# First layer's sum recomputed in the second attention instead of stored, and source rows copied ahead of the exponential

**Profile.** The page is one execution under the profiler, slowest core; times in us unless marked ns, Lnnn a source line. Parts: engine busy times, 40 slices in busy tenths (PEclk is TensorE's granted clock), DMA queues, the critical chain, the costliest instruction groups (busy, mean ns, idle before and its releaser), DMA issues. The chain is left out here.

```text
span 7813.6 us, 129548 instructions
## 1 busy us (share of the span) xinstructions
PE 5671.0 (73%) x31653; PEld 4304.4 (55%) x31653; DVE 5021.6 (64%) x16749; ACT 3967.0 (51%) x8951; POOL 4129.7 (53%) x3964
## 2 busy tenths in 40 slices
PE   0038887887788888799963358888886666666688
PEld 0027666665677777655542246666664444444576
DVE  5865558999566666666666657777774444444566
ACT  4974545666333333334459955555554333333466
POOL 1027776776777777500000047777774888888100
PEclk7569999999999999999975579999998888888899
DMA  5876668999444444366679956666664444443899
GB/s 154 245 219 208 207 205 283 338 336 297 121 130 129 133 129 130 114 221 226 226 280 389 389 205 205 205 205 205 201 201 135 73 71 71 71 71 64 291 396 375
DMA packets 1064803, 1592.33 MB, mean 204 GB/s; under 512 B 217603, under 2 KB 669511, under 8 KB 1064562
## 3 DMA queue, kind: packets, MB, share of 16 engines
q1 hardware_dynamic: 762194, 971.51, 37.9%
q0 software_dynamic: 170464, 259.07, 15.0%
q10 hardware_dynamic: 132048, 360.64, 12.1%
HBM read 892.10 MB, written 696.62 MB: 203 GB/s over the span
## 5 line engine op out<-in xcount | busy, mean ns | idle before, releaser
L611 POOL DMA_INDIRECT f_l_rows<-f_h,f_l_end x2096 | 2015.1, 961 | 1967.3 <-DMA f_l_end<-kept_idx 1328.9
L611 POOL DMA_INDIRECT f_gcn_rows<-f_table,f_gcn_end x1048 | 1056.1, 1008 | 787.8 <-DMA f_gcn_end<-kept_idx 476.7
L2634 PE MATMUL f_gcn_total<-f_gcn_hot,f_gcn_rows 128*128 128x256 f32 (+1 forms) x2096 | 638.3, 448 | 233.0 <-DVE f_gcn_hot L2373 120.4
L604 POOL DMA_INDIRECT f_sum<-f_l_edges_sums,f_l_edges_target x392 | 626.9, 1599 | 147.6 <-issue 117.7
L2784 PE MATMUL f_l_sums<-f_l_message,f_l_hot 128*128 128x136 f32 x5240 | 660.7, 282 | 7.1 <-DVE f_l_hot L2373 5.8
L2784 PEld LDWEIGHTS f_l_sums<-f_l_message,f_l_hot 128*128 128x128 f32 x5240 | 636.0, 193 | 8.4 <-issue 8.1
L2634 PEld LDWEIGHTS f_gcn_total<-f_gcn_hot,f_gcn_rows 128*128 128x128 f32 x2096 | 380.9, 191 | 443.0 <-issue 129.4
L2583 DVE SCALAR_TENSOR_TENSOR f_gcn_y<-f_gcn_product,kept_dis,const_rows 128x128 f32<-128x128 f32 x1572 | 429.0, 341 | 292.5 <-PE f_gcn_product L2646 288.7
L2764 PE MATMUL f_l_kv<-const_matrices,f_l_rows_T 128*128 128x256 f32 x2096 | 567.6, 405 | 2.1 <-ACT f_l_rows_T L2799 2.1
L2807 ACT ACTIVATE f_l_query<-f_l_q 128x512 f32<-128x512 f32 x262 | 156.4, 597 | 753.6 <-PE f_l_q L2769 753.6
L2660 ACT ACTIVATE f_gcn_acc_T<-f_gcn_total 128x768 f32<-128x768 f32 x262 | 212.3, 810 | 619.3 <-PE f_gcn_total L2634 619.3
(11 more groups left out here) (251 smaller groups left out, 13841.8 us busy)
## 6 DMA issues: line engine op xcount, KB each, us to landing
f_gcn_own<-f_table SPq DMA_DIRECT2D x262, 384.0 KB, 5.3
f_table<-f_norm_out SPq DMA_DIRECT2D x131, 384.0 KB, 2.7
f_table<-f_gcn_result ACTq DMA_DIRECT2D x131, 384.0 KB
f_x<-f_gcn_result ACTq DMA_DIRECT2D x131, 384.0 KB
f_h<-f_gcn_normed ACTq DMA_DIRECT2D x131, 384.0 KB
f_l_own<-f_h SPq DMA_DIRECT2D x131, 384.0 KB
f_y<-f_l_y ACTq DMA_DIRECT2D x131, 384.0 KB
f_ffn_ys<-f_y SPq DMA_DIRECT2D x262, 192.0 KB
```

Of the source, the lines that this page charges most:

```text
L604: pool.indirect_dma_start(accumulator, bass.IndirectOffsetOnAxis(ap=st["target"][:, s, lane:lane + 1], axis=0), st["sums"][:, s % 2, lane, ...
L611: pool.indirect_dma_start(rows[:, lane, :], None, table, bass.IndirectOffsetOnAxis(ap=numbers[:, lane:lane + 1], axis=0)).then_inc(done, 16)
L2634: last = nc.tensor.matmul(total[s % 2][:, b, low - b * THIRD:high - b * THIRD], rows[:, s, lane, :], hot[:, s % 2, HOT_AT[lane]:HOT_AT[lan ...
```

**Old kernel.**

| what | value |
|---|---|
| time, median of 3 runs | 7820.76 us (7805.39 to 7821.87) |
| the profiled execution: its own time | 7815.83 us |
| the profiled execution: its span | 7813.6 us |
| mean granted TensorE clock | 0.89 |
| TensorE busy | 5671.0 us (73%) |
| VectorE busy | 5021.6 us (64%) |
| GpSimd busy | 4129.7 us (53%) |
| ScalarE busy | 3967.0 us (51%) |
| HBM read, written | 892.10 MB, 696.62 MB |

**Reference program.**

```python
h = relu(layernorm(x))                            # layer 1: attention over edges, then feed-forward
x = x + L1(h, edge_weight1, edge_index)           # the sum that the change is about
...
    h = x + h; h = batchnorm(h, g1, b1); h_in2 = h
    h = relu(h @ W1 + bf1) @ W2 + bf2
    return batchnorm(h_in2 + h, g2, b2)           # the last scale and shift, one for each feature
h = relu(layernorm(x))                            # layer 2: attention over edges
x = x + L2(h, edge_index)
...
    score = exp(clip(sum_per_head(K[src] * Q[dst]) / sqrt(16), -5, 5))
    wV = segment_sum(V[src] * score, dst); Z = segment_sum(score, dst)
    return wV / (Z + 1e-6)
```

**Patch.** The add stage no longer stores the sum, and its scaling of z moves from ScalarE to VectorE. The second attention loads x and z instead of the sum, scales z on ScalarE between the copies of a round, turns it on TensorE through the accumulator that its normalized rows also use, and adds x on VectorE into a base, to which its own result is added. In both attentions ScalarE's list puts the copy of the next span's source rows ahead of the exponential; in the second attention the normalization steps move along the list as well.

```diff
 # attention1_spans, ScalarE
                 walk(act, n_chunks, [(0, edges_copy_src),
+                                     (1, edges_score),
                                      (0, edges_copy_dst),
...
-                                     (4, store),
-                                     (0, edges_score)])
+                                     (4, store)])
 # add_spans, SyncE
-                walk(sp, n_chunks, [(0, load), (3, store), (6, store_normed)])
+                walk(sp, n_chunks, [(0, load), (6, store_normed)])
 # add_spans, ScalarE
-                walk(act, n_chunks, [(0, norm), (3, apply), (2, ln_deviate)])
+                walk(act, n_chunks, [(3, apply), (2, ln_deviate)])
 # add_spans, VectorE
+                def scale(n, s, turn):
+                    dve.wait_ge(loaded[s], (turn + 1) * 32)
+                    if reused(n, 2):
+                        dve.wait_ge(transposed, n - 1)
+                    nc.vector.tensor_scalar(flat(scaled[:, s % 2, :, :]), flat(zs[:, s, :, :]), k["bn"][:, 2:3], k["bn"][:, 3:4],
+                                            ALU.mult, ALU.add).then_inc(scaled_ready, 1)
-                walk(dve, n_chunks, [(3, ln_centre), (1, ln_sums), (0, add), (1, ln_between), (0, count), (1, ln_var)])
+                walk(dve, n_chunks, [(4, ln_centre), (2, ln_sums), (1, add), (2, ln_between), (0, scale), (2, ln_var), (1, count)])
 # attention2_spans, SyncE
-                walk(sp, n_chunks, [(0, load), (2, load_x)])
+                walk(sp, n_chunks, [(0, load), (3, load_z), (4, load_x)])
 # attention2_spans, VectorE
+                def add_base(n, s, turn):
+                    dve.wait_ge(z_turned, n + 1)
+                    dve.wait_ge(loaded[s], (turn + 1) * 16)
+                    if reused(n, 2):
+                        dve.wait_ge(new_ready, n - 1)
+                    nc.vector.tensor_tensor(base[:, s % 2, :, :].rearrange("p (b r) d -> p b (r d)", b=2), halves(turned),
+                                            xs[:, s % NODE_SLOTS, :, :].rearrange("p (b r) d -> p b (r d)", b=2), ALU.add).then_inc(base_ready, 1)
...
-                walk(dve, n_chunks, [(4, ln_centre),
+                walk(dve, n_chunks, [(1, add_base),
+                                     (4, ln_centre),
...
 # attention2_spans, TensorE
+                def turn_z(n, s, turn):
+                    pe.wait_ge(z_scaled, n + 1)
+                    if reused(n, 1):
+                        pe.wait_ge(base_ready, n)
+                    if reused(n, 6):
+                        pe.wait_ge(copied, n - 5)
+                    for r in range(TILES):
+                        last = nc.tensor.transpose(turned[:, r // 3, r % 3 * D:(r % 3 + 1) * D], scaled[:, s % 2, r, :], k["identity"][:, :])
+                    last.then_inc(z_turned, 1)
                 def turn_normed(n, s, turn):
                     pe.wait_ge(ln["applied"], n + 1)
+                    pe.wait_ge(base_ready, ahead(n, 5))
...
                 walk(pe, n_chunks, [(0, edges_turn_src),
+                                    (1, turn_z),
                                     (2, edges_sum),
                                     (0, edges_turn_dst),
                                     (6, turn_normed),
                                     (0, edges_project)])
 # attention2_spans, ScalarE
+                def scale(n, s, turn):
+                    act.wait_ge(z_loaded[s], (turn + 1) * 16)
+                    if reused(n, 2):
+                        act.wait_ge(z_turned, n - 1)
+                    nc.scalar.activation(flat(scaled[:, s % 2, :, :]), flat(zs[:, s % NODE_SLOTS, :, :]), ACT.Identity, bias=k["bn"][:, 3:4],
+                                         scale=k["bn"][:, 2:3]).then_inc(z_scaled, 1)
                 walk(act, n_chunks, [(0, edges_copy_src),
+                                     (5, norm),
+                                     (1, edges_score),
+                                     (4, ln_deviate),
                                      (5, norm_rest),
+                                     (0, edges_copy_dst),
                                      (5, store_normed),
-                                     (0, edges_copy_dst),
                                      (4, store_new),
                                      (6, copy_turned),
+                                     (0, scale),
                                      (0, edges_copy_query),
-                                     (7, store_turned),
-                                     (4, norm),
-                                     (0, edges_score),
-                                     (3, ln_deviate)])
+                                     (7, store_turned)])
```

More of the change, by code:

```diff
@@ L3052, in _ @@
                 walk(act, n_chunks, [(0, lambda n, s, turn: edges_copy_src(ed, nc, act, n)),
+                                     (1, lambda n, s, turn: edges_score(ed, nc, act, n, s)),
                                      (0, lambda n, s, turn: edges_copy_dst(ed, nc, act, n)),
@@ L3058, in _ @@
                                      (4, take_high),
-                                     (4, store),
-                                     (0, lambda n, s, turn: edges_score(ed, nc, act, n, s))])
+                                     (4, store)])
                 act.wait_ge(bn["eps_set"], 1)
@@ L3181, in _, with add_spans @@
                 bn_finish_scalar(bn, nc, act)
-def add_spans(nc, k, x, z_T, out, out_normed, n_chunks):
+def add_spans(nc, k, x, z_T, out_normed, n_chunks):
     with phase(nc, "f_add") as (sbuf, psum, sem):
@@ L3193, in add_spans @@
         loaded = [sem(f"loaded{s}") for s in range(SLOTS)]
-        stored = [sem(f"stored{s}") for s in range(SLOTS)]
         normed_stored = [sem(f"normed_stored{s}") for s in range(SLOTS)]
@@ L3207, in load @@
                     sp.dma_start(flat(xs[:, s, :, :]), span_of(x, n)).then_inc(loaded[s], 16)
-                def store(n, s, turn):
-                    sp.wait_ge(finished, n + 1)
-                    sp.dma_start(span_of(out, n), flat(result[:, s, :, :])).then_inc(stored[s], 16)
                 def store_normed(n, s, turn):
@@ L3215, in store_normed @@
                     sp.dma_start(span_of(out_normed, n), flat(normed[:, s, :, :])).then_inc(normed_stored[s], 16)
-                walk(sp, n_chunks, [(0, load), (3, store), (6, store_normed)])
+                walk(sp, n_chunks, [(0, load), (6, store_normed)])
                 for s in range(SLOTS):
-                    sp.wait_ge(stored[s], 16 * uses(n_chunks, s))
                     sp.wait_ge(normed_stored[s], 16 * uses(n_chunks, s))
@@ L3225, in _ @@
                 act.wait_ge(ln["eps_set"], 1)
[L3227 to L3233, removed]
                 def apply(n, s, turn):
@@ L3239, in apply @@
                     ln_apply(ln, nc, act, normed[:, s, :, :], result[:, s, :, :], n, s)
-                walk(act, n_chunks, [(0, norm), (3, apply), (2, lambda n, s, turn: ln_deviate(ln, nc, act, n, s))])
+                walk(act, n_chunks, [(3, apply), (2, lambda n, s, turn: ln_deviate(ln, nc, act, n, s))])
             @block.tensor
@@ L3262, in add @@
                     if reused(n, SLOTS):
-                        dve.wait_ge(stored[s], turn * 16)
                         dve.wait_ge(ln["applied"], n - SLOTS + 1)
@@ L3272, in count, with attention2_spans @@
                     ln_count(ln, nc, result[:, s, :, :], s)
[L3274 to L3280, removed]
+                walk(dve, n_chunks, [(4, lambda n, s, turn: ln_centre(ln, nc, dve, n, s)),
+                                     (2, lambda n, s, turn: ln_sums(ln, nc, dve, n, s)), (1, add),
+                                     (2, lambda n, s, turn: ln_between(ln, nc, dve, n, s)), (0, scale),
+                                     (2, lambda n, s, turn: ln_var(ln, nc, dve, n, s)), (1, count)])
+def attention2_spans(nc, k, table, x, z_T, out, out_normed, out_T, n_chunks):
     with phase(nc, "f_l2") as (sbuf, psum, sem):
@@ L3288, in attention2_spans @@
         w_q = k["matrices"][:, w_at + 2, :]
-        xs = sbuf("xs", [P, SLOTS, TILES, D])
+        xs = sbuf("xs", [P, NODE_SLOTS, TILES, D])
+        zs = sbuf("zs", [P, NODE_SLOTS, TILES, D])
+        scaled = sbuf("scaled", [P, 2, TILES, D])
+        base = sbuf("base", [P, 2, TILES, D])
         att = sbuf("att", [P, 2, TILES, D])
@@ L3298, in attention2_spans, with ahead @@
         turned_stored = [sem(f"turned_stored{s}") for s in range(SLOTS)]
-        new_ready = sem("new_ready")
+        z_loaded = [sem(f"z_loaded{s}") for s in range(SLOTS)]
+        new_ready, z_scaled, z_turned, base_ready = (sem(x) for x in ("new_ready", "z_scaled", "z_turned", "base_ready"))
         transposed, copied = (sem(x) for x in ("transposed", "copied"))
         ln = ln_state(sbuf, psum, sem, TILES)
+        def ahead(n, by):
+            return min(n + by, n_chunks - 1) + 1 if isinstance(n, int) else n + by + 1
         with nc.Block() as block:
@@ L3312, in load, with load_z @@
```

(38 more changed lines are left out.)

**Estimate beforehand.** Three stages, each bound differently: add stage by transfers (then VectorE), second attention by TensorE's loop above GpSimd's gather floor, first attention by gathered rows. Gains of 55, 10 and 0 sum to 65 us: 7755 us, between 7690 and 7815.

**After the run.** Faster: a run takes 1.1% less time than it did.

The changed kernel took 7733.1 us (median of 4 runs, 7727.72 to 7735.02) against 7821.32 us for the kernel before in the same comparison: a ratio of 0.9893, 95% interval 0.9876 to 0.9910. The profiled execution took 7734.8 us with a span of 7732.9 us, 80.7 us less than the span of before (7813.6).

A forecast was written before the change was run, and what follows sets the result against it.

The forecast's parts named there:

- the first term: Add stage: one store fewer and scaling moved to VectorE shorten it to 475 us, a gain of 55 us.
- the second: Second attention: copying source rows ahead of the exponential, less six added transposes, gains 10 us in all.
- The add stage was said to be bound by its transfers: Add stage before, 4022 to 4552 us: DMA share 1.01 at 385 GB/s, ScalarE busy 480 of 530 us.
- the 400 of the forecast: Add stage: two loads and one store need three quarters of the transfer time, about 400 us.
- VectorE was to set the pace after the change, with a gain of 55 us: Add stage: scaling, 0.87 us a span, raises VectorE from 344 to 458 us; stage 475 us.
- the 17 us allowed for start and loop: Add stage: allowance taking VectorE's predicted 458 us busy to a stage of 475 us.
- The new order in the second attention was to win 10 us: Second attention: earlier source copy takes up to 0.9 us off the loop, six transposes add about 0.82.
- GpSimd's 10.16 us a span: Second attention: GpSimd's issue of 8 gathers a span, taken as a floor that stays, against TensorE's 10.38 us.
- the most to be had: Second attention: GpSimd's gather floor limits the gain to at most 0.2 us a span.
- No change in the first attention: First attention: TensorE waits 158 us in 109 spans for gathered rows; an earlier copy does not bring them sooner.
- The way to the slower side: Second attention: transposes and waits lengthen the loop 0.8 us a span, 105 us, giving 7871 us; slower chance 0.10.

**Why the total came out near the prediction and two of its terms did not.**

The main cause of the 88 us (7821.32 to 7733.1) is the add stage, which ends 90.8 us earlier. It had two limits at nearly the same height: four transfers of 384 KB a span, at a share of 1.01 of the DMA engines, and ScalarE, busy 480 of 530 us and mostly waiting for VectorE in the rest (27.5 of 34 idle us in the middle 410). The change lifts both, and only both together pay. With the store dropped and the scaling left on ScalarE the stage ended 5.2 us earlier and the kernel took 7820.07 us (1.0004 of before); with the scaling moved and the store put back, 21.4 us earlier and 7805.18 us (0.9991). After the change VectorE sets the pace, busy 422 of 440 us. The forecast was 55 us from this stage and 10 from the second attention; measured were 90.8 us gained and 8.6 lost. So the total came out near partly by luck: the first term was 36 us too small and the second 19 us too large.

*The add stage was said to be bound by its transfers.* That is half of it. A stage with three transfers and the scaling on ScalarE ran at 4.03 us a span, as slow as before, with the transfers at a share of 0.82. The three transfers took 425 us of the DMA engines there (0.82 of 518 us) and not the 400 of the forecast. The sum did not suffer from either, since the prediction took the scaling off ScalarE too and VectorE's 440 us lie above both.

*VectorE was to set the pace after the change, with a gain of 55 us.* The mechanism was right, the term was sized wrongly: the gain was 90.8 us. The scaling of 768 columns was taken as twice that of 384 less a small start, 0.87 us. It takes 0.674 us, which is 0.199 us more than the 0.475 us of 384 columns; twice the columns cost 1.42 times the time. Over 131 spans that is 26 of the 36 us missed. The other 10 us are in the rest of VectorE's work, 334 us after (422.4 less 131 scalings) where it was 344; the 17 us allowed for start and loop came to 18 (440 less 422). The Trainium skill, "VectorE: DVE Perf Modes", section "The perf-mode tier table", lists an fp32 tensor_scalar from SBUF at twice the rate of an fp32 tensor_tensor. The trace agrees: 384 further columns cost 0.199 us in the scaling, but 0.405 us in a tensor_tensor (0.553 us for 384 columns at L2884, 0.958 us for the addition of 768).

*The new order in the second attention was to win 10 us.* Copying the source rows earlier was to shorten the loop of TensorE and ScalarE by a little more than the six added transposes lengthen it, down to the pace of GpSimd's gathers. This step failed: the stage got 8.6 us longer. The order does what was said of it for TensorE. The destination copies of successive rounds, in the timeline of ScalarE, before:

```profile
5202.96 0.60 ACT L2799 ACTIVATE f_l_rows_T<-f_l_edge_turned 128x512 f32<-128x512 f32 x1 [0.41 <-ACT f_l_normed L3403]
...
5212.92 0.60 ACT L2799 ACTIVATE f_l_rows_T<-f_l_edge_turned 128x512 f32<-128x512 f32 x1 [0.41 <-ACT f_l_normed L3403]
```

and after, in a round that did not wait for gathers:

```profile
5202.51 0.58 ACT L2799 ACTIVATE f_l_rows_T<-f_l_edge_turned 128x512 f32<-128x512 f32 x1
...
5211.95 0.57 ACT L2799 ACTIVATE f_l_rows_T<-f_l_edge_turned 128x512 f32<-128x512 f32 x1
```

Such a round takes 9.44 us instead of 9.96, six transposes included. But a round's eight gathers begin 1.25 us apart, 10.0 us in all, so neither order is the limit for long; with the rounds that wait, the mean over the stage is 10.4 us in both kernels. With ScalarE's old order put back in the second attention, all else as changed, the kernel took 7721.92 us (0.9884 of before against 0.9893), the same within the intervals.

What the prediction did not see is that this floor is not fixed. It took GpSimd's 10.16 us a span as given, and the change raised it to 1100 / 850 x 8 = 10.35. The last addition on VectorE reads both its operands from SBUF, and a gather that begins during it is held until about its end. The kernel before had that addition too, and 89 gathers began during it, but more than half of them so late that only 38 were held (15.7 us lost in the stage, by all held gathers); after the change 103 begin during it, and 86 are held (42.0 us). With one operand of that addition taken from an accumulator, in a kernel that leaves the recomputed sum out of its result, the loss fell to 6.4 us and the kernel to 7690.81 us. Its second attention took 1374.9 us, 28.8 less than before: about the 0.2 us a span that the prediction named as the most to be had. The Trainium skill, "SBUF — State Buffer", section "Who interferes with whom", says that a VectorE instruction with two SBUF inputs contends with a GpSimd instruction that reads SBUF, and that the loser is blocked and not slowed; the trace agrees, with 1.50 us instead of 0.95 for a gather that began 0.29 us into the addition. Why the additions and the gathers meet more often now was not tried; that TensorE now waits for the gathers in many rounds (86.7 us in 106) and so runs in step with them is a guess.

*No change in the first attention.* It held: TensorE waits 159.7 us for gathers in the same stretch where it waited 158.0, and the stage keeps its time.

*The way to the slower side*, that the transposes and their waits would lengthen the loop, did not come: a round that does not wait for gathers got shorter, and even in the old order TensorE's waits for the source copies shrank from 93.5 to 14.5 us to make room for them.

**What to carry to other kernels.**

When an engine and the transfers are both near full in a stage, taking work off one alone shows nothing; count what both would need afterwards, and then look for the third that takes over. Before shortening a loop, check whether another engine's issue rate already equals it: here eight gathers at 1.25 us. And look at what the fast engine's operations do to that issue rate, since an addition that did not wait for anything cost 23 us more by where it fell in time (37.8 us of held gathers instead of 15.2).

**What the runs showed of the hardware.**

An indirect gather issued by GpSimd takes 0.95 us, and up to 1.73 us when it begins inside a VectorE addition of 768 fp32 columns with both operands in SBUF; it is held until about 0.12 us before the addition's end (0.29 + 0.55 us into 0.96, the extra being 1.50 - 0.95) and then takes its usual time. Of the gathers that began 0.05 to 0.75 us into that addition every one was held: 36 of 36 in the kernel before, 86 of 86 in the changed one, 69 of 69 with ScalarE's old order put back. Gathers that began in its first 0.04 us were not held (11 of 11 with the old order, 0.95 us each).

The same addition with one operand in an accumulator, 0.958 us as well, holds none of 98. The addition of x to the turned z, which reads an accumulator and SBUF, holds none of 97 either. In the last graph convolution before, a scalar_tensor_tensor with two tensors in SBUF (L2597) holds every one of 127 gathers that begin inside it. A tensor_scalar of 256 or 384 fp32 columns from SBUF (L2373, 0.33 to 0.42 us) holds gathers too, for less long: the longest took 1.19 us, and began 0.05 us into one.
